# Twelve expert tiles listed in a table of their own, between attention and the routed experts

## The edit

The counts of the groups 0 to 12 are kept. From them an early table lists twelve full tiles (the whole 256-row tiles of the first experts), which are loaded and run while the last group goes through its norm, router, ranks and scatter; these steps stand between the tiles, in each engine's order. A late table then lists what is left of each expert, from where the early tiles stopped. All pads are stored by the SyncE queue, where ScalarE's queue stored half of them before. The tile buffers and table buffers move in SBUF, and the value matmuls write 17 of each 32 rows.

```diff
+NE = 2 * RING
+    KEPT = 3
-        TURNS = range(-2, NG + 3)
+        TURNS = range(-2, NG + 1)
+        W_ORDER += [("x2T", LAST, 0), ("x2T", LAST, 1), ("logits", LAST, 0), ("ranks", LAST, 0)]
 # SyncE
-            sp.wait_ge(table_rdy, 1)
-            for e in range(0, E, 2):   # pads, then all scatters and stores
...
+            sp.wait_ge(early_rdy, 1)
+            for j in range(2):
+                sp.wait_ge(scattered[j], 16 * TOP * G * ((NG - KEPT + 1 - j) // 2))
+            sp.wait_ge(t_rdy, NU)
             for k in range(RING):
                 load_tile(0, k)
-            with sp.Fori(1, TILES // RING) as i:
+            store(LAST)
+            for k in range(RING):
+                load_tile(1, k)
+            sp.wait_ge(table_rdy, 1)
+            for e in range(E):
+                row = sp.value_load(pad_row[0:1, e:e + 1], min_val=0, max_val=E * CAP - TR)
+                sp.dma_start(x_rows[bass.ds(row, TR), :]..., pad_rows[:]).then_inc(pads_stored, 16)
+            for j in range(2):
+                sp.wait_ge(scattered[j], 16 * TOP * G * (NG // 2))
+            sp.wait_ge(pads_stored, 16 * E)
+            with sp.Fori(2, TILES // RING) as i:
 # GpSimd
-            for k in range(RING):
-                add_tile(0, k)
+            root2(LAST)
+            scatter(LAST - 1)
+            pool.wait_ge(early_rdy, 1)
...
+            for j in range(NE):
+                add_tile(j // RING, j % RING)
+                if j == 6:
+                    scatter(LAST, range(0, G))
+                if j == 7:
+                    scatter(LAST, range(G, TOP * G))
+            pool.wait_ge(table_rdy, 1)
 # ScalarE
+            first_weights_hi(0, 0)
+            first_weights_hi(1, 1)
+            normal_x1(LAST)
+            act.activation(gelu_loaded[:], gate_in[:, 0:1], ACT.Gelu)
+            for j in range(NE):
+                gelu_tile(j // RING, j % RING)
+                if j == 1: x2_out(LAST, 0)
+                if j == 2: x2_out(LAST, 1)
+                if j == 4:
+                    act.wait_ge(lm_rdy, NG)
+                    act.activation(prob[:], logit[:], ACT.Exp, scale=1.0 / TEMP).then_inc(ex_rdy, 1)
+                if j + 2 == NE: act.wait_ge(table_rdy, 1)
+                first_weights_hi(j + 2, j % 2)
 # VectorE
+                    if w == 1 and tail == NG - KEPT:
+                        kept_counts()
+                    if w == 3 and t == NG:
+                        early_table()          # counts -> twelve tiles, about 22 small instructions
                     if w == 3 and has_tail:
                         logits_out(tail)
...
+            residual(NB - 1)
+            statistics2(NB - 1)
+            moments2(LAST)
+            destinations(LAST - 1)
             first_weights(0, 0)
+            normal_x1(LAST)
             x_out(0, 0)
...
+            def last_group(j):
+                def between(half):     # 0: ahead of x_out, 1: ahead of y_out of tile j
+                    if (j, half) == (2, 1): logits_out(LAST)
+                    if (j, half) == (4, 0): two_best(LAST)
+                    if (j, half) == (4, 1): picked(LAST)
+                    if (j, half) == (5, 1): ranks_out(LAST); gates(LAST); destinations(LAST)
+                    if (j, half) == (6, 0): late_counts()
+                    if (j, half) == (6, 1): late_rows_of()
+                    if (j, half) == (7, 0): late_table()
+                return between
+            for j in range(NE):
+                tile(j // RING, j % RING, last_group(j))
 # TensorE
-            pe.wait_ge(table_rdy, 1)
+            pe.wait_ge(early_rdy, 1)
+            pe.wait_ge(o_read, NB)
+            pe.wait_ge(x1_rdy, NB)
...
+            def last_group(j):         # between hidden(j + 1) and tile_transposed(j + 2)
+                def between():
+                    if j == 0: x1_transposed(LAST, 0)
+                    if j == 1: x1_transposed(LAST, 1)
+                    if j == 2: router(LAST)
+                    if j == 5: ranks(LAST)
+                return between
+            for j in range(NE):
+                tile(j // RING, j % RING, last_group(j))
+            pe.wait_ge(table_rdy, 1)
```

More of the change, by code:

```diff
@@ L54, in gated_xattn_moe @@
     LISTED = TILES + 2
+    LATER = LISTED - NE
     CAP = N + TR
@@ L60, in gated_xattn_moe @@
     x_rows = nc.dram_tensor("routed_rows", (E * CAP + TR, W), F32, kind="Internal").ap()
+    KEPT = 3
+    assert (TOP * G * S * (NG - KEPT) - E * (TR - 1)) // TR >= NE and NE <= N // TR
     assert TILES % RING >= 2 and S == P and D == KC * P and ctx_in.shape[1] == P and NH * DH == D
@@ L128, in gated_xattn_moe @@
         tile_edge = sb("tile_edge", [1, MAXT])
-        n_tiles = sb("n_tiles", [1, E])
-        ends = sb("ends", [1, E])
-        tile_no = sb("tile_no", [1, LISTED])
+        LEAD = 4
+        early_n = sb("early_n", [1, LEAD + E])
+        late_n = sb("late_n", [1, LEAD + E])
+        sums = sb("sums", [1, 3, LEAD + E])
+        done = sb("done", [1, E + 1])
+        early_rows = sb("early_rows", [1, E])
+        late_rows = sb("late_rows", [1, E])
+        counts = sb("counts", [1, E])
+        early_over = sb("early_over", [1, E, NE])
+        early_past = sb("early_past", [1, NE, E])
+        early_past_rows = sb("early_past_rows", [1, NE, E])
+        tile_no = sb("tile_no", [1, LATER])
+        tile_at = sb("tile_at", [1, LATER])
+        late_at = sb("late_at", [1, LATER])
         tile_half = sb("tile_half", [1, LISTED // 2 + 1, 2])
+        t_first = sb("t_first", [1, LISTED])
+        t_exp = sb("t_exp", [1, LISTED])
+        t_row = sb("t_row", [1, LISTED])
         pad_row = sb("pad_row", [1, E], I32)
@@ L136, in gated_xattn_moe @@
         t_fence = tile_half[:].rearrange("o h s -> o (h s)")[:, 1:LISTED + 1]
-        tile_fence = t_fence.bitcast(I32)
+        tile_fence = sb("tile_fence", [1, LISTED], I32)
         with ExitStack() as attention_phase:
@@ L156, in gated_xattn_moe @@
             k_a = first("k_a", [P, 2, QUADS, G * P])
-            v_a = first("v_a", [P, 2, G, NH, ROWS])
+            v_a = first("v_a", [P, 2, G, NH, DH + 1])
             pT = first("pT", [P, 3, 2, QUADS, P])
@@ L171, in gated_xattn_moe @@
         w1 = sb("w1", [P, E, KC, H])
[L172 to L178, removed]
+        xt = sb("xt", [P, RING, T, W])
         w1s_hi = sb("w1s_hi", [P, 2, KC, H], F32R)
@@ L188, in gated_xattn_moe @@
         y = sb("y", [P, 2, T, D])
-        xt = sb("xt", [P, RING, T, W])
+        over = sb("over", [1, E, MAXT])
+        past = sb("past", [1, LATER, E])
+        past_rows = sb("past_rows", [1, LATER, E])
         psX = ps("psX", [P, 4, 512])
@@ L213, in gated_xattn_moe @@
         w_full = sem("w_full")
+        psO_zero = sem("psO_zero")
         cT_ev, xT_ev, q_ev, k_ev, v_rdy = sem("cT_ev"), sem("xT_ev"), sem("q_ev"), sem("k_ev"), sem("v_rdy")
@@ L223, in gated_xattn_moe @@
         hi_rdy, lo_rdy = sem("hi_rdy"), sem("lo_rdy")
-        table_rdy, pads_stored = sem("table_rdy"), sem("pads_stored")
+        early_rdy, table_rdy, pads_stored = sem("early_rdy"), sem("table_rdy"), sem("pads_stored")
         xt_ld = [signal(f"xt_ld{k}", step=16) for k in range(RING)]
@@ L270, in gated_xattn_moe @@
         ]
+        LAST = NG - 1
+        SHARED = len(W_ORDER)
+        W_ORDER += [("x2T", LAST, 0), ("x2T", LAST, 1), ("logits", LAST, 0), ("ranks", LAST, 0)]
         W_NO = {job: n for n, job in enumerate(W_ORDER)}
@@ L280, in w_bank @@
         def w_bank(what, g, c):
-            return psW[:, W_NO[what, g, c] % 2]
+            n = W_NO[what, g, c]
+            return psW[:, n % 2 if n < SHARED else 1]
         def st_unit(t, w):
@@ L334, in _ @@
                     sp.dma_start(dst, src).then_inc(w_ld, 16)
-            sp.wait_ge(setup, 11)
+            sp.wait_ge(setup, 17)
             sp.dma_start(out[N:N + TR, :].rearrange("(a p) n -> p a n", p=P), pad_rows[:, :, 0:D]).then_inc(pad_stored, 16)
@@ L432, in _ @@
                     load_expert(t)
-            sp.wait_ge(table_rdy, 1)
-            for e in range(0, E, 2):
[L436 to L444, removed]
             def load_tile(i, k):
@@ L474, in _ @@
                       allow_small_or_imprecise_dtypes=True).then_inc(setup, 1)
-            pool.iota(tile_no[:], pattern=[[1, LISTED]], base=0, channel_multiplier=0,
+            pool.iota(tile_no[:], pattern=[[1, LATER]], base=0, channel_multiplier=0,
                       allow_small_or_imprecise_dtypes=True).then_inc(setup, 1)
+            pool.iota(tile_at[:], pattern=[[TR, LATER]], base=0, channel_multiplier=0,
+                      allow_small_or_imprecise_dtypes=True).then_inc(setup, 1)
+            for zeros in (early_n, late_n, sums, done):
+                pool.memset(zeros[:], 0.0).then_inc(setup, 1)
+            pool.memset(t_first[:], 1.0).then_inc(setup, 1)
             pool.wait_ge(const, 1)
@@ L487, in _ @@
             pool.memset(before16[:], 1.0).then_inc(setup, 1)
-            pool.wait_ge(setup, 9)
```

(175 more changed lines are left out.)

4 lines of the change are left out of this document (3 added, 1 removed).

## The program it belongs to

```python
x = x + jnp.tanh(g_xattn[0]) * _L0_xattn_ref(_layernorm(x, axis=-1), ctx_1024, mask, Wq, bq, Wkv, bkv, Wp, bp)
# in _L0_ffn_ref, on the layer norm of x: B 64, S 128, D 256, E 8, H 512
logits = jnp.einsum('bsd,de->bse', x, Wg) + bg
probs = jax.nn.softmax(logits / TEMP, axis=-1)
vals, idx = jax.lax.top_k(probs, K)                       # K = 2
onehot = jax.nn.one_hot(idx, E, dtype=x.dtype)
mask = jnp.einsum('bske,bsk->bse', onehot, vals)
gates = mask / (jnp.sum(mask, axis=-1, keepdims=True) + EPS)
h = jax.nn.gelu(jnp.einsum('bsd,edh->besh', x, W1) + b1[None, :, None, :], approximate=False)
out = jnp.einsum('besh,ehd->besd', h, W2) + b2[None, :, None, :]
y = jnp.einsum('bse,besd->bsd', gates, out)
x = x + jnp.tanh(g_ffn[0]) * y
```

## Where the time went without the edit

| what | value |
|---|---|
| median of 3 runs (lowest, highest) | 1110.76 us (1105.11, 1113.49) |
| the profiled execution's own time | 1111.23 us |
| its span in the profile | 1109.1 us |
| mean granted TensorE clock | 0.944 |
| TensorE busy, share of the span | 1016.3 us, 92% |
| VectorE busy | 818.5 us, 74% |
| ScalarE busy | 580.2 us, 52% |
| GpSimd busy | 570.6 us, 51% |
| scatter, L522 (GpSimd, x128), mean of one | 981 ns |
| add to the output, L565 (GpSimd, x142), mean of one | 1781 ns |
| rows of a tile, 272 KB, issue to landing | 2.9 us |

### Profiler output for the unedited kernel

How to read it: one execution, slowest core, us unless ns; L and a number is a source line. 1 busy time by engine, 2 the same in 40 slices (tenths; PEclk the granted TensorE clock), 3 DMA queues, 4 the chain that set the end, 5 groups by cost and what they waited for, 6 DMA issues and landing times.

```text
span 1109.1 us, 32464 instructions
## 1 busy us (share of the span) xinstructions
PE 1016.3 (92%) x11440; PEld 863.8 (78%) x11441; DVE 818.5 (74%) x2048; ACT 580.2 (52%) x1117; POOL 570.6 (51%) x447
## 2 busy tenths in 40 slices
PE   3899999999999999999986259999999999999993
PEld 1567777777777777777665159999999999999993
DVE  0257877887778887777874448888888888888882
ACT  1255455554555554555431046666666666666661
POOL 7323364655646445545232505655555556555654
PEclk9899999999999999999975569999999999999997
DMA  5454455654555545544451334555455545555543
GB/s 119 116 116 111 101 153 160 172 134 114 154 162 143 139 90 129 146 135 107 113 195 55 118 105 72 93 82 97 80 92 83 95 80 93 83 95 81 93 73 38
DMA packets 115570, 122.42 MB, mean 110 GB/s; under 512 B 22416, under 2 KB 100880, under 8 KB 115472
## 3 DMA queue, kind: packets, MB, share of 16 engines
q1 hardware_dynamic: 82960, 82.71, 29.1%
q0 software_dynamic: 26592, 36.46, 19.4%
q10 hardware_dynamic: 5920, 1.90, 0.7%
HBM read 56.12 MB, written 47.60 MB: 94 GB/s over the span
## 4 chain that ended last, share of the span: by engine, by line
PE 80%; DVE 6%; DMA 5%; issue 3%; SPq 2%; ACTq 1%; POOL 1%; ACT 1%; POOLq 0%; DVEq 0%
PE psX L1220 16%; PE psP L1234 16%; PE psX L1035 11%; PE psP L1056 5%; PE psW L1111 5%; PE psW L1118 5%; PE psP L1077 5%; PE psW L1127 4%; DMA out<-y,xt 3%; PE psW L1136 3%; PE psW L1205 3%; PE psX L1042 2%; PE psW L1097 2%; PE psW L1104 2%; SPq L370 2%
## 5 line engine op out<-in xcount | busy, mean ns | idle before, releaser
L565 POOL DMA_INDIRECT out<-y,xt x142 | 252.9, 1781 | 217.5 <-DMA out<-y,xt 147.9
L706 ACT ACTIVATE hT<-psX,b1s 128x256 f32<-128x256 f32 x284 | 138.7, 488 | 164.7 <-PE psX L1220 164.7
L601 ACT ACTIVATE pT<-psX 128x1024 f32<-128x1024 f32 x128 | 130.9, 1023 | 148.1 <-PE psX L1042 146.6
L746 DVE TENSOR_REDUCE nm<-psX 128x8 f32<-128x1024 f32 x128 | 156.5, 1222 | 57.8 <-PE psX L1035 55.0
L1220 PE MATMUL psX<-xe_hi,w1s_hi 128*128 128x256 f32 x568 | 163.0, 287 | 3.3 <-DVE xe_lo L948 3.3
L1234 PE MATMUL psP<-w_hi,h_hi 128*128 x568 | 165.9, 292 | 0.0
L1220 PE MATMUL psX<-xe_hi,w1s_lo 128*128 128x256 f32 x568 | 161.7, 285 | 0.0
L1220 PE MATMUL psX<-xe_lo,w1s_hi 128*128 128x256 f32 x568 | 161.5, 284 | 0.0
L522 POOL DMA_INDIRECT routed_rows<-rows,dest_no x128 | 125.6, 981 | 68.2 <-issue 34.3
L1234 PE MATMUL psP<-w_hi,h_lo 128*128 x568 | 160.3, 282 | 0.0
L1234 PE MATMUL psP<-w_lo,h_hi 128*128 x568 | 160.2, 282 | 0.0
(11 more groups left out here) (153 smaller groups left out, 2113.3 us busy)
## 6 DMA issues: line engine op xcount, KB each, us to landing
xt<-routed_rows SPq DMA_DIRECT2D x71, 272.0 KB, 2.9
cg<-in_ctx SPq DMA_DIRECT2D x16, 512.0 KB
xg<-in_x SPq DMA_DIRECT2D x16, 512.0 KB
k_a<-k_d SPq DMA_DIRECT2D x128, 64.0 KB, 2.4
q_a<-q_d SPq DMA_DIRECT2D x128, 64.0 KB, 2.4
xr<-in_x SPq DMA_DIRECT2D x16, 512.0 KB
out<-xr SPq DMA_DIRECT2D x16, 512.0 KB
q_a<-m_sb SPq DMA_DIRECT2D x256, 2.0 KB
```

Source lines behind the costliest of these rows:

```text
L565: pool.indirect_dma_start(out, bass.IndirectOffsetOnAxis(ap=xt[:, k, a_, ID:ID + 1].bitcast(U32), axis=0), y[:, k % 2, a_, :], None, compu ...
L601: act.activation(pT[:, s % 3].rearrange("p i j k -> p (i j k)"), psT.rearrange("p i n -> p (i n)"), ACT.Exp).then_inc(p_rdy, 1)
L706: act.activation(hT[:, m], h, ACT.Gelu, bias=b1s[:, k % 2, m:m + 1])
L746: dve.tensor_reduce(nm[:, n % 2, 0:NH].rearrange("p (j i) -> p i j", i=STRIPS)[:, 2 * hf:2 * (hf + 1)], psS.rearrange("p i (j k) -> p i j ...
```

## A guess before measuring

The prediction took TensorE to bound the routed experts at 6.16 us a tile. Winning 37 us and giving back 4, 6 and 2 us left a 25 us gain, so it expected 1086 us, between 1076 and 1097.

## Measured

Faster: a run takes 1.6% less time than it did.

The kernel with the change takes 1093.2 us (median of 4 runs, 1091.77 to 1097.44); the kernel before, with the runs made beside it, 1112.12 us. The ratio is 0.9838, 95% interval [0.9808, 0.9867]: 1.6% faster, some 18 us. The profiled execution took 1091.77 us, its span is 1090.0 us.

What follows compares the result with a forecast made beforehand.

Steps and rivals of the forecast that it cites:

- the 25 us: Net gain forecast for the whole kernel: 37 us won before the first tile, less 4, 6 and 2 us given back.
- TensorE sets the pace at 6.16 us a tile: In the routed experts, TensorE was taken as the bound, 6.16 us a tile at full clock.
- The first hidden matmul comes 37 us earlier: Between attention and tiles: the first tile needs only the last residual, so its first hidden matmul starts near 611.5, 37 us earlier.
- TensorE's work for the last group costs 4 us: Between the tiles: TensorE's transposes, router and ranks for the last group would give back about 4 us.
- VectorE has 0.84 us a tile to spare: In tiles 2 to 7, 12 us of VectorE's small instructions would meet 0.84 us spare a tile and lose 6 us.
- How much the buffers hid: In tiles 4 to 7, buffers would hide 2 us of VectorE's overrun of about 8 us.
- The scatters cost 2 us: The last group's eight scatters would hold up the adds and the load of tile 12, 2 us more.
- The clock as a danger for all twelve tiles: Early stalls keep TensorE at half clock: 74 us more, about 1160 us; slower by over 1% was given 0.03.
- the give-back: Losses set against the 37 us: 4 us TensorE's last-group work, 6 us VectorE's small instructions, 2 us scatters.

## Afterwards

### Why the prediction came near, and where it was off

The main cause of the gain: with an early table the rows of the first six tiles are loaded before attention ends (issued from 594.54 us on, the last residual at 603.73), so the first tile no longer waits for the last table's pad stores and the load behind them. The overlap of the last group's steps with the twelve tiles, as the change places them, adds almost nothing to it: with all of these steps put ahead of the first tile the kernel took 1095.84 us against 1093.2 (0.9858 and 0.9838 of the time before, with intervals that overlap), and in the traces tile 13, from which on the kernels run alike, started 105.3 us after the last residual (the end of attention) against 105.6. With the loads, too, put back behind table, pads and scatters it took 1108.67 us (0.9975 of the time before, against 0.9838 with the change), and the first hidden matmul started 44.3 us after the last residual instead of 27.0. The overlap is worth something once GpSimd's scatters of the last group are out of the way: with all eight behind tile 5 the kernel took 1088.77 us, 7.1 less than with everything ahead of the first tile, and tile 13 started 100.4 us after the last residual.

Point by point:

- *1086 us, between 1076 and 1097, faster.* It is 1093.2 us. The direction and the range held; of the 25 us about 18 to 19 came, and 16.7 in the two traces if tile 13 is counted from the last residual (105.6 us against 122.3).
- *TensorE sets the pace at 6.16 us a tile.* So it is where nothing stands between the tiles. In tiles 7 to 9 VectorE set it, and in tile 6 ScalarE and VectorE together.
- *The first hidden matmul comes 37 us earlier, as its table fits into a hole of VectorE and it needs only the last residual.* It came 38.5 us earlier in the profiles. 2.1 us of this are an attention stage that ended earlier in that execution, within the 5.8 us by which its end varies between profiles; the change's own part is 36.4 us.
- *TensorE's work for the last group costs 4 us.* It was 2.8, at full clock, inside the tiles.
- *VectorE has 0.84 us a tile to spare, so 12 us of small instructions cost 6 us.* This step failed. The 12 us were right (12.1 in the trace), the spare time was not. It was taken as period less busy time, and the 5.32 us busy were read over 6.40 us, more than a tile; over 330 us of later tiles it is 5.2 of 6.16. But in those tiles VectorE waited for TensorE only 0.08 us a tile, and about 0.6 us pass while its queue reads the tile's expert ahead of the weight split. Between the bias adds of tiles 3 and 7, where 11.5 of the 12.1 us stand, VectorE took 36.7 us in place of the 24.6 of four undisturbed tiles: 12.1 us longer. TensorE waited 9.4 us for the input splits that VectorE makes of each tile's rows, where 6 were forecast; the 0.65 us of this ahead of tile 6 come in part from ScalarE, for which VectorE waited 0.49 us. With the 2.84 us step that fills the late table's rows done twice, tile 13 came 2.9 us later. How much the buffers hid, 2 us in the forecast, no run tells apart.
- *The scatters cost 2 us.* They cost about 5: 3.45 us of waiting for tile 12's load and 1.6 of slower clock behind it. With the eight scatters placed behind tile 5, where GpSimd had idled 7.45 us, the kernel took 1088.77 us and tile 13 came 5.2 us earlier.
- *The clock as a danger for all twelve tiles.* It was not that large, and not nothing: after each wait of 3.4 to 4.3 us the matmuls ran at the half level for some microseconds (granted clock 0.92, 0.84 and 0.73 in the three 10 us windows from 660 on and 0.83 in the one from 700 on, 1.00 in the four before 660). The sum had no term for it, and it is 5.3 us: 1.5 and 2.2 in the first layers of tiles 8 and 9, 1.6 in tile 12.

So the give-back was priced at 12 us and was 19.6: 9.4 of waiting for input splits, 3.45 for a load, 2.8 of TensorE's own work and 5.3 for the clock, less what the first two tiles won by running faster than in the kernel before (10.1 us against 11.7). And the forecast counted the last group's whole chain as won once it stood between the tiles, at a price of 12 us; with the chain put ahead of the tiles instead, tile 13 started no later. Of a chain that is mostly VectorE's own work, tiles that keep VectorE full hide little.

The Trainium skill's page "VectorE: DVE Perf Modes", section "The TRN2 errata — SBUF-src ops pay a fixed extra latency per instruction", says that a VectorE instruction pays a fixed cost, measured at about 150 cycles, at a clock of 0.96 GHz, whatever its size. This trace agrees: a 1x8 subtract of the late table took 0.15 us, and most 1x61 steps took 0.18 to 0.21. Two steps of which neither reads the other's result started 0.08 us apart, though (666.52 and 666.60), so a part of it overlaps.

### What to carry to other kernels

Read an engine's spare time from what it waits for, not from period less busy time: register reads and issue gaps fill a queue without showing as busy. Before work is interleaved into a pipeline, ask which engine does it; if that is an engine with no waits, the overlap hides little beyond the time in which the chain waits for others, and starting the transfers early may be most of the gain. Then look what else the interleaved work holds up: here eight scatters in the wrong place cost about 5 us, as much as the overlap won. A test is cheap: put the overlapped work in one block ahead of the pipeline and keep the early loads.

### What the runs showed of the hardware

- With all loads put behind them, eight pad stores of 272 KB with a row number read from a table kept the SyncE queue 9.0 us, about 1.13 us each, while the DMA engines were busy 65 to 90% from 636 to 646 us. In the kernel before, two queues took 4.94 and 5.49 us for four each, side by side, and the DMA engines were full (share 1.05, 360 GB/s from 636 to 640 us). At that rate the 2.2 MB would take 6.2 us, an estimate from these rows: on one queue the issue was the longer part. The Trainium skill's page "DMA: Bandwidth & Descriptors", section "Issuing engines are not separate DMA queues", says that issuing from several engines saves only the sequencer's time, usually small beside the transfer; here that time was the larger of the two.
- Going from gelu to exp and back in mid-pipeline cost ScalarE two table loads of 1.28 us each, at 642.59 and 645.08 us. VectorE then waited 0.49 us for the gelu of tile 5, and TensorE 0.65 us for the input split of tile 6. With 1.23 us of VectorE's weight split ahead of it left out, VectorE waited 1.63 us there and TensorE still 0.65, so this wait comes through ScalarE. No run took the two loads alone away, so their price stays open.
- The attention stage of the same code ended at times 5.8 us apart in six profiles. A difference of 2 us in the medians of two kernels is then better settled by distances inside the traces.
